# Two windowed transformer layers on eight cores: row stores moved to GpSimd, shorter waits at the seams, projection steps ahead of the scores

## The chip, the cores and the metric

The kernel runs on the 8 cores of one Trainium2 chip. Each core has its own half sequence and works alone: no core waits for another. The metric is the device time of the slowest core, in microseconds (us). The median of three runs of the kernel before is 3659.36 us.

## The reference, cut to what matters

x has 4 sequences of 8192 rows of 1024 numbers. Two blocks follow each other, both on a layer norm of x and both added to x:

```
x = x + attn(layernorm(x))      # blocks of 128 rows, causal, one head of 1024
x = x + ffn(layernorm(x))       # two layers of:
#   h = shift_token(x)          # second half of the columns comes from the row before
#   q, k, v = split(h @ wqkv);  q, k = l2norm * scale, rotary
#   x = x + local_attention(q, k, v) @ wo      # 8 heads of 64, window 512, looks one window back
#   h = layernorm(shift_token(x));  a, g = split(h @ w1 + b1)
#   x = x + (a * gelu(g)) @ w2 + b2            # 1024 -> 2 x 2730 -> 1024
```

Each core computes 4352 rows of its own plus a halo, 4992 rows or 39 blocks of 128 in all.

## The kernel before, in words

The work is written out by hand, engine by engine. `Prog.emit` (lines 54 to 65) appends an instruction to the list of one engine, so that all instructions stand in the profile under one line (L61); rows are told apart by the names of their tiles. An instruction waits only for what its `need` list names, and each engine takes its own list strictly in order. A DMA is issued by the engine in whose list it stands: SP ("sync") for most, GpSimd (POOL) for those that change the number type, ScalarE (ACT) for some weights. If a DMA has to wait for its data, everything behind it in that list waits too.

There are five phases (`build`, from line 282): `phase1` (the 128-row attention, tiles named p_), `attn` and `mlp` of layer 0 (a0_, m0_; the profile writes a_ and m_), and `attn` and `mlp` of layer 1. Between two phases stands `phase` (lines 322 to 337): every engine waits for the marks of all four compute engines, and all but TensorE also for the DMAs that are not in `early`.

Blocks go in groups of 4 (`GROUPS`; the last, group 9, has 3). `weave` (line 130) merges two lists of steps for one group: a main list, and a side list that prepares the next group, by the costs that their steps yield. `paced` (line 147) puts one step of another list after every so many.

`phase1`: `main(g)` (line 596) makes q (p_qp) and scores (p_sc) of group g, then `out_rows(g - 1)` (line 545): the output product p_yp, VectorE's scaled add into p_x, row statistics, and per block on GpSimd a normalisation into p_xf, of which there are two buffers. p_xf is stored twice: as f32 rows to `xfsp`, issued by SP (line 589), and as bf16 rows to `xfb`, issued by GpSimd (`put_rows`). Behind `out_rows` follows `load(g + 2)` (line 660): four x blocks of 512 KB, issued by SP; each waits for the normalisation of the block that had its buffer. The side list `prep(g + 1)` takes VectorE's statistics of loaded blocks; in VectorE's list they stand ahead of p_mx, the row maximum of group g's scores. In the last group all of `attn_rows(0, [0, 1])` (line 708) is put out first: eight transposing loads of `xfb` into xT, with four table loads.

`attn`: `scores(g)` (line 946) is the main list: per pair of heads the score matmuls a_sc, their mask, Exp on ACT into a_pT, and the products with v (a_av), whose division a_rd, a_ot is on VectorE. The side list `side(g + 1, g - 1)` (line 1062) has `step_q` (a projection of 8 matmuls, a_pr; one each for q, k and v of a block), `step_n` (normalisation, GpSimd), `step_r` (transposes of q and k by SP's DMA into a_qT and a_kT), and for group g - 1 `step_o`, `step_p`, `step_s` (transpose, output projection, store). Scores of group g + 1 need the a_qT of all its blocks. For the first group with scores, ga, all projections come before. After every 7 side steps of layer 0 one piece of `narrow` goes out, a GpSimd DMA that rewrites f32 weights as bf16 in DRAM. At the head of the last group stands the load of the first fifth of w1 into w1a (line 1113), and `mlp_rows` (line 395), which loads xa and takes the statistics of the first mlp group, is paced into the side list. Where block 5 (`OWN_B`) is loaded, `shifted` (line 362) puts a small multiply by a flag on VectorE that waits for that load. The first xa block of layer 0 is loaded in three pieces, of 128 half rows, 127 half rows and one.

`mlp`: `load_weights` (line 1159) issues the rest of w1 and w2 from ACT, `prep` transposes and scales, `up` (m_pu, Gelu on ACT) and `down` (m_pd) follow per group. `residual(j)` (line 1260) loads a residual block from SP and adds b2r on GpSimd; VectorE adds m_pd to it. In the last group of layer 0, between `up` and `down`, eight transposing loads and four table loads for the next attention go to SP (line 1314).

Of the kernel before, what the change touches and what calls it, by code (L numbers as in the profile page):

```python
# [154 lines left out]
class MK:  # L155
# [126 lines left out]
    def build(self):  # L282
        es = ExitStack()
        nc, p = self.nc, self.p
        with es:
# [36 lines left out]
            def phase(fn, *a):  # L322


                marks = [(s, s.count) for s in self.esem.values()]
                moved = [(s, s.count) for n, s in self.dslots.items() if n not in early]
                for e in ENGINES:
                    p.waits(e, [m for m in marks + (moved if e != "tensor" else []) if m[1] > 0])
                with ExitStack() as pes:
                    def psb(name, shape, dt=F32):  # L330
                        return pes.enter_context(nc.sbuf_tensor(name, shape, dt))

                    def pps(name, shape, dt=F32):
                        return Buf(pes.enter_context(nc.psum_tensor(name, shape, dt)).ap())
                    self.sb = psb
                    self.ps = pps
                    fn(*a)
# [87 lines left out]
    def attn_rows(self, b_lo, groups, need):  # L425

        srcb, toks = (self.xfb, self.xfb_tok) if b_lo == 0 else (self.xlb, self.xlb_tok)
        for g in groups:
            for j in range(4 * g, 4 * g + 4):
                T = self.xT[j % 8]  # L430
                T.full = self.turned(T.t.rearrange("p (g w) -> p g w", g=8), srcb[j * 128:(j + 1) * 128, :],
                                     f"xt{j % 8}", list(need) + T.free + toks[j] + (toks[j - 1] if j > b_lo else []))
                if j - b_lo < 4:
                    t = self.tabr[j - b_lo]
                    t.full = self.dma("sync", t.t, self.inp["tab"][j * 128:(j + 1) * 128, :], f"tb{j - b_lo}",
                                      need=list(need) + t.free)

    def phase1(self):  # L440
# [104 lines left out]
        def out_rows(g):  # L545
# [38 lines left out]
            for i, j in enumerate(blocks):  # L584
# [4 lines left out]
                self.xf_tok[j] = dma("sync", self.xfsp[j * 128:(j + 1) * 128, :], f.t[:], f"sf{j % 2}",  # L589
# [115 lines left out]
        for g in range(NG):  # L705
            side = prep(g + 1) if g + 1 < NG else iter(())
            if g == NG - 1:
                self.attn_rows(0, [0, 1], [rel[-1]])
            weave(main(g), 17 + (9 if g else 0), side, 4 * 1250.0)
# [5 lines left out]
    def attn(self, li, b_lo, q_lo, src, src_tok, dst, dst_tok, m_next):  # L715
# [346 lines left out]
        def side(gq, gp):  # L1062
# [27 lines left out]
            for c in paced(itertools.chain(*seq), pieces, 7):  # L1090
                yield c
# [3 lines left out]
        jobs = [("w1", 0, 2), ("w1", 0, 3), ("w2", 0, 0), ("w2", 0, 1)] if li == 0 else []  # L1095
# [9 lines left out]
        for g in range(ga, NG):  # L1105
# [4 lines left out]
            if g == NG - 1:  # L1110

                done = [(self.esem[e], self.esem[e].count) for e in ("tensor", "gpsimd")]
                self.w1a_tok = self.load_w1("sync", li, 0, self.w1a[:].rearrange("p (g n) -> p g n", g=8), done)
# [7 lines left out]
            if g == NG - 1:  # L1121
                beside = paced(beside, self.mlp_rows(m_next, 0), 1)
            weave(scores(g), m_cost, beside, s_cost)
            if g == NG - 1:
                for _ in beside:
                    pass
# [10 lines left out]
    def mlp(self, li, m, dst, dst_tok):  # L1137
# [15 lines left out]
               dma("sync", b1c[:], self.inp["b1pc"][li], "c2"),  # L1153
               dma("sync", b2r[:], self.inp["b2r"][li], "c3")]
# [105 lines left out]
        def residual(j):  # L1260
# [4 lines left out]
            b.full = op("gpsimd", "tensor_tensor", b.t[:], b.t[:], b2r[:], ALU.add, need=[ld] + t_c)  # L1265
# [40 lines left out]
        def both(gi):  # L1306
# [3 lines left out]
            if ahead:  # L1310
# [3 lines left out]
                self.attn_rows(b_lo, [1, 2], up_done)  # L1314
            for _ in down(gi):
                yield 1
# [9 lines left out]
        load_weights(())  # L1326
        for _ in prep(0):
            pass
        z.append(op("vector", "memset", h3_of(21, 0, 512), 0.0))
        if skip:  # L1330
            z.append(op("vector", "memset", sap(h3.t, 0, [[512, 16], [1, skip]]), 0.0))
            z.append(op("vector", "memset", sap(wide, 13312, [[512, 5], [1, skip]]), 0.0))
# [98 lines left out]
```

How the kernel before makes its waits and increments, by code:

```python
        def fn(h, meth=meth, args=args, kw=kw, inc=inc, incn=incn):  # L60
            ins = getattr(h, meth)(*args, **kw)
            if inc is not None:
                ins.then_inc(inc.h, incn)
# [3 lines left out]
    def wait(self, eng, tok):  # L67
        if tok is None:
            return
        sem, val = tok
        wm = self._wm[eng]
        if wm.get(id(sem), -1) >= val:
            return
        wm[id(sem)] = val
        self.ops[eng].append(lambda h, s=sem.h, v=val: h.wait_ge(s, v))
```

## Time and profile before

| what | value |
|---|---|
| runs, us | 3648.88, 3659.36, 4114.47 |
| median, us | 3659.36 |
| the profiled execution's own time, us | 3661.82 |
| its span on the slowest core (core 0), us | 3660.3 |
| spans of the eight cores, us | 3614.6 to 3660.3 |
| TensorE busy, us (share of the span) | 3215.1 (88%) |
| VectorE, ScalarE, GpSimd busy, us | 1260.4, 869.9, 1084.1 |
| moved by DMA | 428.68 MB, mean 117 GB/s |

Busy TensorE time includes matmuls at half clock, so 88% is not 88% of its peak. The rows below are of core 0. In a timeline each line gives start (us), length (us), engine, line, operation, tiles written and read, count, and in brackets the idle time of that engine before it and what ended it. PEclk is the granted clock as a share of the full one, 2.4 GHz; 0.50 is 1.2 GHz.

### The profile page before, as it was taken

Reading aid. Unit: us, or ns where it says so; the run is one execution under the profiler, and the core shown is the slowest. Engines: PE = TensorE matmul, PEld = TensorE weight load, DVE = VectorE, ACT = ScalarE, POOL = GpSimd, SP = SyncE. Lnnn points to the kernel's source line nnn. Section 1 sums busy time; section 2 is a strip of 40 time slices with the busy share of each in tenths; the row PEclk is TensorE's granted clock in tenths of the full one; section 3 lists DMA queues with packets and bytes.
Section 4 is the critical chain, followed back from the end, with each engine's and each line's share of the span. In section 5 each row is a group of like instructions: output and inputs, shape, how many; then the busy total and the mean of one; then the engine's idle time right before and its main releaser. Section 6 shows DMA issues by size and latency. Waiting matters only on the chain.

```text
span 3660.3 us, 53064 instructions; the slowest of 8 cores (3614.6 to 3660.3 us)
## 1 busy us (share of the span) xinstructions
PE 3215.1 (88%) x19394; PEld 1566.1 (43%) x19394; DVE 1260.4 (34%) x2239; ACT 869.9 (24%) x1324; POOL 1084.1 (30%) x977
## 2 busy tenths in 40 slices
PE   6877785798944999999999968999479999999998
PEld 2433442344422544444444524444234444444445
DVE  2355543444422223222222224445222223222221
ACT  1211112555630111111111114666211111111111
POOL 4255535444310222222222124444111221212212
PEclk9998997899977999999999988999789999999999
DMA  9644477788557343444333254564552121221211
GB/s 162 144 139 148 150 195 137 137 170 169 138 140 222 84 92 85 99 102 93 86 76 81 61 129 99 155 161 132 190 198 87 64 75 61 84 87 65 74 51 65
DMA packets 341328, 428.68 MB, mean 117 GB/s; under 512 B 208594, under 2 KB 243666, under 8 KB 340050
## 3 DMA queue, kind: packets, MB, share of 16 engines
q1 hardware_dynamic: 290098, 324.61, 30.9%
q0 software_dynamic: 38512, 70.27, 12.5%
q10 hardware_dynamic: 12464, 30.41, 2.5%
q8 instruction: 160, 2.62, 0.3%
q14 instruction: 94, 0.77, 0.1%
HBM read 298.06 MB, written 167.77 MB: 127 GB/s over the span
## 4 chain that ended last, share of the span: by engine, by line
PE 72%; DMA 10%; DVE 4%; POOL 4%; issue 3%; SPq 3%; ACTq 2%; ACT 2%; DVEq 0%; POOLq 0%
PE m_pu L61 34%; PE m_pd L61 17%; PE a_pr L61 10%; PE p_yp L61 4%; PE a_sc L61 4%; SPq L61 3%; DMA p_x<-xin 2%; ACTq L61 2%; DMA a_qT<-a_qn 2%; PE a_av L61 1%; DVE p_st L61 1%; DMA swo<-fwo 1%; POOL a_t L61 1%; DMA xfb<-p_xf 1%; ACT a_pT L61 1%
## 5 line engine op out<-in xcount | busy, mean ns | idle before, releaser
L61 PE MATMUL m_pu<-wA,m_w1b 128*128 128x512 bf16 (+3 forms) x4752 | 981.2, 367 | 0.0
L61 PEld LDWEIGHTS m_pu<-wA,m_w1b 128*128 128x128 bf16 x4752 | 462.6, 98 | 491.6
L61 ACT ACTIVATE wA<-m_pu,m_b1c 128x512 bf16<-128x512 f32 (+5 forms) x396 | 262.5, 663 | 1632.3 <-PE m_pu L61 1515.0
L61 PE MATMUL m_pd<-m_w,m_h 128*128 128x512 bf16 x2208 | 508.4, 380 | 13.7 <-DVE m_xr L61 13.7
L61 PE MATMUL a_pr<-wA,w1a 128*128 128x512 bf16 x1744 | 446.4, 399 | 28.3 <-DVE a_t L61 15.4
L61 ACT ACTIVATE a_pT<-a_sc,a_nb 128x1024 bf16<-128x1024 f32 (+1 forms) x344 | 364.1, 1101 | 318.7 <-PE a_sc L61 318.7
L61 DVE SCALAR_TENSOR_TENSOR m_h<-m_pu,m_b1c,wA 128x512 bf16<-128x512 f32 (+3 forms) x288 | 207.4, 721 | 658.7 <-ACT wA L61 658.7
L61 PE MATMUL m_pu<-wA,w1a 128*128 128x512 bf16 (+3 forms) x1440 | 305.1, 374 | 27.1 <-DVE m_h L61 25.3
L61 PEld LDWEIGHTS m_pd<-m_w,m_h 128*128 128x128 bf16 x2208 | 214.2, 98 | 262.7 <-issue 17.4
L61 POOL TENSOR_TENSOR m_xr<-m_xr,m_b2r 128x1024 f32<-128x1024 f32 x69 | 162.0, 2349 | 505.5 <-DMA m_xr<-xbsp 357.6
L61 DVE TENSOR_TENSOR a_t<-a_pr,a_tm 128x512 f32<-128x512 f32 x288 | 185.5, 687 | 365.8 <-ACT a_sq L61 309.5
L61 POOL TENSOR_TENSOR mrs<-mrs,mhalf 128x1 f32<-128x1 f32 x69 | 39.3, 570 | 788.3 <-DVE mrs L61 724.3
L61 PEld LDWEIGHTS a_pr<-wA,w1a 128*128 128x128 bf16 x1744 | 166.8, 102 | 202.1 <-issue 68.1
L61 DVE TENSOR_TENSOR m_xr<-m_pd,m_xr 128x512 f32<-128x512 f32 x138 | 95.3, 691 | 448.7 <-PE m_pd L61 427.2
L61 PEld LDWEIGHTS m_pu<-wA,w1a 128*128 128x128 bf16 x1440 | 142.8, 99 | 186.7 <-issue 38.2
L61 PE MATMUL a_sc<-a_qT,a_kT 64*128 64x384 bf16 (+3 forms) x1104 | 122.0, 312 | 107.9 <-DMA a_qT<-a_qn 88.8
L61 PE MATMUL m_pd<-m_w,wA 128*128 128x512 bf16 x828 | 201.2, 379 | 0.0
L61 PE MATMUL p_yp<-p_wvo,p_uT 128*128 128x512 bf16 x624 | 155.9, 406 | 29.9 <-DVE p_x L61 29.0
L61 PE MATMUL a_av<-a_vw,a_pT 128*128 128x65 bf16 x2720 | 125.3, 194 | 60.9 <-DVE a_ot L61 60.6
L61 POOL TENSOR_TENSOR a_qn<-a_t,a_nr 128x1024 bf16<-128x1024 f32 (+1 forms) x74 | 137.3, 1856 | 133.5 <-ACT a_nr L61 127.3
L61 PE MATMUL a_pr<-wA,a_oT 128*128 128x512 bf16 x560 | 148.2, 397 | 31.1 <-DMA a_oT<-a_ot 31.1
L61 POOL TENSOR_TENSOR a_t<-a_t 128x1024 f32<-128x1024 f32 (+1 forms) x74 | 169.6, 2292 | 0.0
(94 smaller groups left out, 2715.5 us busy)
## 6 DMA issues: line engine op xcount, KB each, us to landing
p_x<-xin SPq DMA_DIRECT2D x39, 512.0 KB, 9.7
xfsp<-p_xf SPq DMA_DIRECT2D x39, 512.0 KB, 2.8
a_xr<-xfsp SPq DMA_DIRECT2D x35, 512.0 KB, 6.9
xasp<-a_xr SPq DMA_DIRECT2D x35, 512.0 KB, 3.4
m_xr<-xasp SPq DMA_DIRECT2D x35, 512.0 KB, 5.9
xlsp<-m_xr SPq DMA_DIRECT2D x35, 512.0 KB, 2.9
a_xr<-xlsp SPq DMA_DIRECT2D x35, 512.0 KB, 6.5
xbsp<-a_xr SPq DMA_DIRECT2D x35, 512.0 KB, 2.9
```

What stands on the lines that cost most here:

```text
L61: ins = getattr(h, meth)(*args, **kw)
```

## The change

In `phase`, TensorE waits for VectorE and ScalarE only. In `phase1`, the f32 row store to `xfsp` is issued by GpSimd, ahead of the bf16 store of the same rows. `attn_rows` becomes a list of eight steps, paced one to two steps into the last group's `main` and, in `mlp`, into the last `down`. In `attn`, the first fifth of layer 0's w1 is rewritten as bf16 with the other pieces, one piece goes out after 6 side steps instead of 7, the first side steps (9 for group ga, 4 for each later one) are put out before a group's scores, w1a is loaded by ACT after the last group's scores, and the first two xa loads stand at the head of the last group. In `mlp`, VectorE's scaling no longer waits for b2r, and the clearing of the padding is done by GpSimd ahead of `prep(0)`.

```diff
             def phase(fn, *a):
-                marks = [(s, s.count) for s in self.esem.values()]
+                marks = {e: (s, s.count) for e, s in self.esem.items()}
                 moved = [(s, s.count) for n, s in self.dslots.items() if n not in early]
                 for e in ENGINES:
-                    p.waits(e, [m for m in marks + (moved if e != "tensor" else []) if m[1] > 0])
+                    over = list(marks.values()) + moved
+                    p.waits(e, [m for m in ([marks["vector"], marks["scalar"]] if e == "tensor" else over) if m[1] > 0])
...
     def attn_rows(self, b_lo, groups, need):
...
+                yield 1
...
         def out_rows(g):
...
-                self.xf_tok[j] = dma("sync", self.xfsp[j * 128:(j + 1) * 128, :], f.t[:], f"sf{j % 2}",
+                self.xf_tok[j] = dma("gpsimd", self.xfsp[j * 128:(j + 1) * 128, :], f.t[:], f"sf{j % 2}",
                                      need=[a])
...
-            if g == NG - 1:
-                self.attn_rows(0, [0, 1], [rel[-1]])
-            weave(main(g), 17 + (9 if g else 0), side, 4 * 1250.0)
+            ahead = self.attn_rows(0, [0, 1], [rel[-1]]) if g == NG - 1 else iter(())
+            weave(paced(main(g), ahead, 2), 17 + (9 if g else 0), side, 4 * 1250.0)
...
-            for c in paced(itertools.chain(*seq), pieces, 7):
+            for c in paced(itertools.chain(*seq), pieces, 6):
...
-        jobs = [("w1", 0, 2), ("w1", 0, 3), ("w2", 0, 0), ("w2", 0, 1)] if li == 0 else []
+        jobs = [("w1", 0, 0), ("w1", 0, 2), ("w1", 0, 3), ("w2", 0, 0), ("w2", 0, 1)] if li == 0 else []
...
-                self.w1a_tok = self.load_w1("sync", li, 0, self.w1a[:].rearrange("p (g n) -> p g n", g=8), done)
+                w1_due = done
...
             if g == NG - 1:
-                beside = paced(beside, self.mlp_rows(m_next, 0), 1)
+                rows = self.mlp_rows(m_next, 0)
+                next(rows)
+                next(rows)
+                beside = paced(beside, rows, 1)
+            for c in itertools.islice(beside, 9 if g == ga else 4):
+                s_cost -= c
             weave(scores(g), m_cost, beside, s_cost)
             if g == NG - 1:
-                for _ in beside:
-                    pass
+                self.w1a_tok = self.load_w1("scalar", li, 0, self.w1a[:].rearrange("p (g n) -> p g n", g=8), w1_due)
...
-               dma("sync", b1c[:], self.inp["b1pc"][li], "c2"),
-               dma("sync", b2r[:], self.inp["b2r"][li], "c3")]
+               dma("sync", b1c[:], self.inp["b1pc"][li], "c2")]
+        t_b2 = dma("sync", b2r[:], self.inp["b2r"][li], "c3")
...
-            b.full = op("gpsimd", "tensor_tensor", b.t[:], b.t[:], b2r[:], ALU.add, need=[ld] + t_c)
+            b.full = op("gpsimd", "tensor_tensor", b.t[:], b.t[:], b2r[:], ALU.add, need=[ld, t_b2])
...
-                self.attn_rows(b_lo, [1, 2], up_done)
-            for _ in down(gi):
+            rows = self.attn_rows(b_lo, [1, 2], up_done) if ahead else iter(())
+            for _ in paced(down(gi), rows, 2):
                 yield 1
...
         load_weights(())
+        z.append(op("gpsimd", "memset", h3_of(21, 0, 512), 0.0))
+        if skip:
+            z.append(op("gpsimd", "memset", sap(h3.t, 0, [[512, 16], [1, skip]]), 0.0))
+            z.append(op("gpsimd", "memset", sap(wide, 13312, [[512, 5], [1, skip]]), 0.0))
         for _ in prep(0):
             pass
-        z.append(op("vector", "memset", h3_of(21, 0, 512), 0.0))
-        if skip:
-            z.append(op("vector", "memset", sap(h3.t, 0, [[512, 16], [1, skip]]), 0.0))
-            z.append(op("vector", "memset", sap(wide, 13312, [[512, 5], [1, skip]]), 0.0))
```

## Rows read from the trace of the kernel before

**Rows 1.** Busy us by stage: PE, PEld, DVE, ACT, POOL; then PEclk, DMA share, GB/s

```profile
116.00:552.00 436.00, 348.95 (x2115) 176.12 (x2114) 222.97 (x414) 77.02 (x181) 200.19 (x169) 0.91 0.53 159
552.00:1117.00 565.00, 424.85 (x3648) 213.39 (x3648) 230.24 (x430) 262.66 (x367) 230.50 (x223) 0.87 0.71 149
1117.00:2157.00 1040.00, 987.88 (x4908) 471.19 (x4908) 280.04 (x467) 132.58 (x199) 203.67 (x228) 0.97 0.41 100
```

**Rows 2.** Who waited for whom: total us, times, longest, whole span

```profile
PE p_yp L61 <- DVE p_x L61: 29.0, 9, 6.1
PE a_sc L61 <- DMA a_qT<-a_qn: 88.8, 15, 19.6
```

**Rows 3.** The same view, TensorE, attention of layer 1 alone

```profile
PE a_sc L61 <- DMA a_qT<-a_qn: 30.0, 7, 10.8
```

**Rows 4.** Timeline of TensorE, one group of phase 1

```profile
234.96 3.62 PE L61 MATMUL p_yp<-p_wvo,p_uT 128*128 128x512 bf16 x16
243.69 7.38 PE L61 MATMUL p_yp<-p_wvo,p_uT 128*128 128x512 bf16 x24 [5.12 <-DVE p_x L61]
```

**Rows 5.** Timelines of SP, POOL and DVE, the same group

```profile
224.06 2.99 SPq L61 DMA_DIRECT2D p_x<-xin  x4
219.85 1.19 POOL L61 TENSOR_SCALAR p_xf<-p_x,p_nm,p_rs 128x1024 f32<-128x1024 f32 x1 [2.23 <-DMA xfb<-p_xf]
224.11 0.73 POOL L61 DMA_DIRECT2D xfb<-p_xf  x1 [0.54 <-POOL p_xf L61]
239.58 0.69 DVE L61 TENSOR_REDUCE p_mx<-p_sc 128x4 f32<-128x512 f32 x1
```

**Rows 6.** DMA issues of the page: size, median us to landing

```profile
p_x<-xin SPq DMA_DIRECT2D x39, 512.0 KB, 9.7
m_xr<-xasp SPq DMA_DIRECT2D x35, 512.0 KB, 5.9
```

**Rows 7.** Timelines of PE and ACT at the seam from phase 1 to attention 0

```profile
561.12 7.39 PE L61 MATMUL a_pr<-wA,w1a 128*128 128x512 bf16 x24 [11.56 <-POOL p_xf L61]
573.10 16.85 PE L61 MATMUL a_pr<-wA,w1a 128*128 128x512 bf16 x64 [4.59 <-DVE a_t L61]
566.50 0.60 ACT L61 ACTIVATE a_sq<-a_pr 128x512 f32<-128x512 f32 x1 [31.47 <-DMA xfb<-p_xf]
```

**Rows 8.** Timeline of TensorE, heads of attention groups

```profile
626.37 1.04 PE L61 MATMUL a_sc<-a_qT,a_kT 64*128 64x512 bf16 x4 [19.60 <-DMA a_qT<-a_qn]
...
730.29 1.04 PE L61 MATMUL a_sc<-a_qT,a_kT 64*128 64x512 bf16 x4 [7.68 <-DMA a_qT<-a_qn]
...
2483.10 0.61 PE L61 MATMUL a_sc<-a_qT,a_kT 64*128 64x512 bf16 x4 [2.23 <-DMA a_qT<-a_qn]
...
2484.04 4.23 PE L61 MATMUL a_pr<-wA,w1a 128*128 128x512 bf16 x12
```

**Rows 9.** Timeline of TensorE, the last group of attention 0

```profile
1066.05 1.26 PE L61 MATMUL a_av<-a_vw,a_pT 128*128 128x65 bf16 x20 [34.63 <-DVE a_ot L61]
```

**Rows 10.** The chain that ended last, last groups of both attentions: start, us, what

```profile
1030.45 21.79 SPq L61
1052.28 10.63 DMA xa<-xasp
...
2578.42 13.34 DMA xa<-xbsp
```

**Rows 11.** Busy time, clock, DMA share and GB/s during that xa load

```profile
1056.00:1058.00 2.00, 0.00 (x0) 0.00 (x0) 0.00 (x0) 0.00 (x0) 0.00 (x0) 0.50 0.07 25
```

**Rows 12.** Timelines of ACT and PE at the start of mlp 0

```profile
1118.22 43.27 ACTq L61 DMA_DIRECT2D m_w<-sw  x2
1164.55 10.40 PE L61 MATMUL m_pu<-wA,w1a 128*128 128x386 bf16 x48 [15.07 <-DVE m_h L61]
```

**Rows 13.** Timelines of PE and SP at the end of mlp 0

```profile
2144.10 6.06 PE L61 MATMUL m_pd<-m_w,m_h 128*128 128x512 bf16 x16 [13.68 <-DVE m_xr L61]
2135.19 0.42 SPq L61 DMA_DIRECT2D m_xr<-xasp  x1
```

## The prediction

> **What bounds the kernel now.** I read the busy times by stage first. In the mlp stage TensorE has 988 of 1040 us; in phase 1 it has 349 of 436 and in attention 0 425 of 565, and there the granted clock is 0.91 and 0.87 instead of 1 [rows 1]. No other engine comes near its stage's length, so TensorE bounds the mlps, and elsewhere it is stopped again and again, after which it runs a while at 1.2 GHz. The waits name the stops. TensorE stood 29.0 us for VectorE's p_x in phase 1, nine times, and 88.8 us for a_qT in the two attentions, fifteen times [rows 2]. The timelines and the chain then show the single long stops: 34.6 us in attention 0's last group [rows 9], 13.7 at the end of mlp 0 [rows 13], 15.1 at the start of mlp 0 [rows 12]. The change touches each of these places. Every sum below is made against the profiled execution, 3661.8 us; it lies 2.5 above the median of the runs, which I neglect.
>
> **Phase 1, the row stores.** In the group shown TensorE does 16 matmuls of p_yp, waits 5.12 us, and does 24 in 7.38 [rows 4]. At the 0.226 us each of the first 16, 24 take 5.4, so the half clock behind the stop costs another 2.0. The wait ends with p_x, which needs p_mx, and p_mx starts at 239.58 [rows 5], though the scores were done when p_yp started at 234.96: ahead of p_mx in VectorE's list are the statistics of four x blocks, whose loads SP issued only from 224.06 on, together, behind the last f32 store [rows 5]. With those stores off SP, each load goes as soon as its own block is normalised. The price is on GpSimd: one issue more per block, of 0.73 us and the 0.54 ahead of it [rows 5]. The third and fourth normalisations wait for the stores of the first two (2.23 us at the third now), and these now have f32 rows ahead of them in one queue. Adding it up, I get the four normalisations' ends at about 214, 217, 223 and 226.5 instead of 214, 216, 221 and 223.6. So three loads go 10, 7 and 2 us earlier and the fourth, now the last of four issues that end at 227.05, at the same time, but no longer in a bunch. In the bunch a load takes 9.7 us (median), a lone one of the same size 5.9 [rows 6]. The fourth then lands between 232.4 and 236.2, 1.5 us of statistics follow, and p_mx starts between 235.3 and 237.9: 1.7 to 4.3 us earlier. Eight groups have this wait with 3.5 us on average; a part of about 1 us stays in any case, for p_mx, Exp and the division are longer than the 3.6 us of p_yp. I take 2.3 for each, 18, and the clock's 2.0 for a little under half of them, 7: 25 us. Bounds: 0, if the loads are held by the transfers, and 38. What is late next is still the fourth load.
>
> What is behind the new wait: GpSimd's bf16 store and its next normalisation, and nobody but the loads waits for those.
>
> (A rule speaks against this edit. The Trainium skill, page "DMA: Bandwidth & Descriptors", section "Issuing engines are not separate DMA queues", says that all issuers share the same 16 engines and that another issuer saves only the sequencer's time for issuing. By it the sum would lose these 25 us. I weigh it as a rival below.)
>
> **Seam from phase 1 to attention 0.** TensorE no longer waits for GpSimd's last p_xf, 11.56 us [rows 7]. That is worth nothing: it fills the three buffers of a_pr with 24 matmuls and then waits for VectorE anyway, 4.59 us now [rows 7], longer then. The other engines start when the last store has landed, ACT at 566.5 [rows 7], and the three f32 stores on GpSimd come ahead of it: 3 x 1.27 = 3.8 us, of which I take 3 (bounds 0 and 6), a loss. The eight transposing loads, now one per two steps, stand in SP's list between stores that nobody awaits before the seam: 0.
>
> **First group with scores (ga).** TensorE waits 19.6 us for a_qT in layer 0 [rows 8] and 10.8 in layer 1 [rows 3]. Nine steps are four projections, 32 matmuls, 7 us at 0.226; both waits hold them, their inputs were loaded long before, and the work is missing from the group afterwards. 14 us together (bounds 10 and 16).
>
> **The other heads.** Four steps hold 12 matmuls, 2.7 us. Of the 88.8 us, 58.4 are left without these two heads, over 13. Eight heads are like that at 2483.10: 2.23 us idle, and then 12 matmuls in 4.23 us, 1.5 more than 2.7 [rows 8]. The 12 now cover the wait, and with it the fall of the clock: 3.7 each, 29.8. This is tight, since the cover is 2.7 and the wait 2.2 to 2.7. The other five look like 730.29, 7.68 us [rows 8]: I take 2.7 off each, and no clock. But four of these lie in layer 0 while the weights are rewritten, where the DMA share over the attention is 0.71 [rows 1]; eight pieces more and one per 6 steps make that 17% denser, 1 us each. 13.5 - 4 = 9.5. Together 39 (bounds 10, if the chain to a_qT only moves with the work, and 55).
>
> **Last group.** In attention 0 TensorE stands 34.6 us [rows 9] because VectorE waits, ahead of the division of a_av, for the xa load of block 5. SP issues it only at 1052.28, after standing 21.8 us, and it lands 10.6 later [rows 10]. In that time the DMA share is 0.07, 1 of 16 engines, and 25 GB/s [rows 11]: that is the piece of 127 half rows, 254 KB, 10.2 us on one engine, and it only moves when the converting w1a load is through. Without w1a in front, this piece runs from about 1033 to 1043.5 and block 5 lands at about 1045 instead of 1063. The second block's statistics, 1.6 us, now stand ahead of the division as well: 16 us gained (bounds 10 and 24). In layer 1 no such piece exists; the xa load takes 13.3 us [rows 10] behind w1a on the same queue. A lone load takes 5.9 [rows 6], so 7.4 less at most; less 1.6 for the statistics and 1 for the residual loads ahead: 4.7. The w1a load goes to the tail, beside the last transposes of a_oT. What a loaded DMA does to a transpose is the difference of the two heads, 7.68 - 2.23 = 5.4; between 0 and that I take 2.5 at each tail: -5. Waiting behind it on ACT is nothing before the seam.
>
> **Start of the mlps.** VectorE no longer waits for b2r, and the clearing goes to GpSimd, idle there. TensorE would begin m_pu earlier. But its long wait comes after 32 of these matmuls, for m_h, hence for Gelu, and ACT stands 43.27 us in issuing the w2 loads [rows 12]; that is not touched. 0 in both layers (bounds 0 and 5).
>
> **End of mlp 0.** The second residual load is issued at 2135.19, behind all eight transposes, and the stop is 13.68 us, with 16 matmuls in 6.06 instead of 3.62 behind it [rows 13]. Paced, it goes behind one transpose, some 20 us earlier, and the stop and its 2.4 us of clock vanish. The third goes behind four, about 2130, and with 5.9 us of landing [rows 6] and the add is there before the last matmul at 2140.7. 15.5 us (bounds 12 and 16).
>
> Sum: 25 - 3 + 14 + 39 (29.8 + 9.5) + 16 + 4.7 - 5 + 15.5 = 106. 3661.8 - 106 gives 3555 us, 2.9% less.
>
> **Rivals.**
> Phase 1 gives nothing. For it: in the group's store and load stretch the loads and both stores of a group are 5 MB whoever issues them, and the p_x landings of 9.7 us [rows 6] may come from that alone. Against it: SP's loads visibly start in one bunch after the last normalisation. 3661.8 - 81 = 3581.
> The heads give nothing: a_qT moves back with the earlier work, or the denser pieces eat it. For it: four heads of layer 0 are long because of transfers. Against it: at the quiet heads 2.7 of cover meets 2.2. 3661.8 - 67 = 3595.
> Slower: the two normalisations that wait for stores. Both stores of a block are in one queue now. If its landing grows by d, the fourth load goes 2d later than I count, in 8 groups, 16 d, in a stage where nothing hides it. From d = 5.1 us on, 16 d eats the 81 us of the rest; at 8 us the time is 3661.8 - 81 + 128 = 3709. For it: the third normalisation waits 2.23 us already [rows 5]. Against it: now the fourth does not wait at all.
>
> **How the numbers follow.** Forecast 0.64, phase 1 nothing 0.17, heads nothing 0.14, slower 0.05. The forecast's own range is 3520 to 3590. I predict 3555; low 3508 takes the upper bounds of phase 1, heads and last groups nearly together, high 3618 nearly both of the first two rivals at once. About what can be told from no change is 2%, that is 3586. Of the forecast 0.59 lies below that, of the first rival 0.11, of the second 0.04: faster 0.74. The last rival gives 0.03 for slower, the rest 0.23 is within 2%.
>
> **What would show it.** Right: p_yp's wait for p_x near 1 to 2 us and its 24 matmuls near 5.4; quiet a_sc heads without an a_qT wait and PEclk near 1 there; a_av's stop near 18 us in attention 0; no stop in m_pd at the end of mlp 0; ACT's 43 us and the 15 us stop of m_pu unchanged. Wrong: x loads that still land when they do now; p_xf waits on GpSimd over 5 us; heads whose wait only shrinks by less than 1 us; a_oT landing more than 5 us later at the tails.

## The result and the profile after

The changed kernel takes 3607.2 us (median of three runs, 3606.45 to 3621.87); the kernel before took 3659.36. The ratio is 0.9888 with a 95% interval of 0.9866 to 0.9910. So it is faster by about 1.1%, clear of noise but not beyond the 2%. I had forecast 3555, 2.9% less; the time lies inside my range. The profiled execution after took 3607.2 us against 3661.8 before: 54.6 less, half of the 106 that my sum took off it. Executions in which the cores of one die ran at a lower granted clock, such as that of 4114.47 us, are left out of the ratios, and of the one stage reading that rests on such an execution (best_part) only the other die's cores are used.

The spans of two cores after, core 6 being now the slowest and core 0 the one of the rows ahead of the prediction:

```profile
core 0: 3589.4 us, clock 0.953
...
core 6: 3605.6 us, clock 0.951
```

Core 0 won 71 us, core 6 (3650.8 us before) only 45. One core says little, so from here on I take means over the eight cores. Each stage is cut at events that TensorE's timeline shows in every core; "forecast" is my sum, put on the same cuts. In what follows the stretch of an attention runs from its first a_sc to its last a_av, its tail from there to its last a_pr.

| from ... to | before | after | change | forecast |
|---|---|---|---|---|
| start ... end of the last p_yp (phase 1) | 538.4 | 530.6 | -7.8 | -25 |
| ... first a_sc of attention 0 | 74.7 | 76.6 | +1.9 | in the next row |
| ... last a_av of attention 0 | 469.2 | 450.2 | -19.0 | -37.9 for both rows |
| ... last a_pr of attention 0 (tail) | 14.1 | 19.9 | +5.7 | +2.5 |
| ... last m_pu of mlp 0 | 995.1 | 994.5 | -0.6 | 0 |
| ... last m_pd of mlp 0 | 43.3 | 28.6 | -14.8 | -15.5 |
| ... first a_sc of attention 1 | 45.0 | 48.3 | +3.3 | in the next row |
| ... last a_av of attention 1 | 428.9 | 397.6 | -31.3 | -32.9 for both rows |
| ... last a_pr of attention 1 (tail) | 14.5 | 20.5 | +6.0 | +2.5 |
| ... last m_pd of mlp 1 | 1003.0 | 1004.2 | +1.3 | 0 |

The sum is -55. Some 17 us are missing in phase 1, 21 in attention 0, 5 in attention 1 and 7 in the tails. The waits of TensorE on core 0, whole span, show where:

```profile
PE a_pr L61 <- DMA a_oT<-a_ot: 71.5, 17, 12.4
...
PE a_sc L61 <- DMA a_qT<-a_qn: 20.1, 5, 9.8
PE p_yp L61 <- DVE p_x L61: 18.9, 10, 3.6
```

The wait for a_qT, 88.8 us before [rows 2], is down to 20.1, as meant. But a wait for a_oT, which the rows ahead of the prediction don't show, now leads the list.

**Phase 1.** The group of [rows 4, 5] after, from the timelines of GpSimd, SP, VectorE and TensorE on core 0:

```profile
215.24 0.56 POOL L61 DMA_DIRECT2D xfsp<-p_xf  x1 [0.56 <-POOL p_xf L61]
218.78 1.19 POOL L61 TENSOR_SCALAR p_xf<-p_x,p_nm,p_rs 128x1024 f32<-128x1024 f32 x1 [2.25 <-DMA xfb<-p_xf]
224.07 1.19 POOL L61 TENSOR_SCALAR p_xf<-p_x,p_nm,p_rs 128x1024 f32<-128x1024 f32 x1 [2.27 <-DMA xfb<-p_xf]
214.77 10.90 SPq L61 DMA_DIRECT2D p_x<-xin  x3
233.98 0.69 DVE L61 TENSOR_REDUCE p_mx<-p_sc 128x4 f32<-128x512 f32 x1
238.10 5.34 PE L61 MATMUL p_yp<-p_wvo,p_uT 128*128 128x512 bf16 x24 [2.60 <-DVE p_x L61]
```

The loads now go one by one, the first at 211.59 and the other three from 214.77 to 225.67, and p_mx starts 4.1 us after the scores began (229.9), where it was 6.6: 2.5 earlier, a little more than the 2.3 I took. TensorE waits 2.60 instead of 5.12, and its 24 matmuls take 5.34 us, 0.22 each. But the third and the fourth normalisation both wait now, and in the next group TensorE still waits 3.10 us, and the 24 take 7.03 again:

```profile
283.11 7.03 PE L61 MATMUL p_yp<-p_wvo,p_uT 128*128 128x512 bf16 x24 [3.10 <-DVE p_x L61]
```

**Attention.** In attention 1 the heads of groups run as I wrote: the wait for a_qT fell from 21.9 us in 6.9 waits to 6.3 in 2.1. In attention 0 the group behind ga keeps its wait (10.59 us before, 9.78 after, core 0). Each of the next three groups has lost its a_qT wait and got two a_oT waits instead, one at its first output product, one at its last. The total for a_oT on core 0 before, in the same stretch, and then one such group after (TensorE):

```profile
PE a_pr L61 <- DMA a_oT<-a_ot: 8.2, 2, 4.9
```

```profile
733.94 1.07 PE L61 MATMUL a_pr<-wA,a_oT 128*128 128x512 bf16 x4 [3.12 <-DMA a_oT<-a_ot]
...
755.20 1.84 PE L61 MATMUL a_pr<-wA,a_oT 128*128 128x512 bf16 x4 [3.24 <-DMA a_oT<-a_ot]
```

Behind the second one 4 matmuls take 1.84 us, which take 1.03 in a group without a stop. Over the whole stretch and all cores, a_qT (without ga's) fell from 36.2 to 10.2 us and a_oT rose from 9.2 (2.9 times) to 35.2 (9.9 times): exchanged, not removed.

**Last group of attention 0**, TensorE, SP and VectorE:

```profile
1024.66 1.26 PE L61 MATMUL a_av<-a_vw,a_pT 128*128 128x65 bf16 x20 [21.20 <-DVE a_ot L61]
1037.52 1.49 PE L61 MATMUL a_pr<-wA,a_oT 128*128 128x512 bf16 x3 [9.99 <-DMA a_oT<-a_ot]
1001.26 31.56 SPq L61 DMA_DIRECT2D xa<-xasp  x7
1033.01 11.01 SPq L61 DMA_TRANSPOSE a_oT<-a_ot  x3
1028.16 1.29 DVE L61 BATCH_NORM_STATS2 mst<-xa 128x6 f32<-128x512 f32 x2 [3.65 <-DMA xa<-xasp]
1030.30 1.29 DVE L61 BATCH_NORM_STATS2 mst<-xa 128x6 f32<-128x512 f32 x2 [0.28 <-DMA xa<-xasp]
1032.40 0.42 DVE L61 TENSOR_TENSOR a_ot<-a_av,a_rd 128x256 bf16<-128x256 f32 x1
```

The stop of a_av is 21.20 instead of 34.63 [rows 9] (I said near 18), but a stop of 9.99 for a_oT follows it. The transposes stand in SP's list behind seven xa issues that take 31.56 us, but that is not what holds them: they need the last division of a_ot, which VectorE does only at 1032.40, behind the statistics of two more xa blocks that wait for their loads. It ends at 1032.82, and SP issues the first transpose at 1033.01. On all eight cores the issue comes 0.1 to 0.2 us after that division.

**Ends and starts.** At the end of mlp 0 the stop of 13.68 [rows 13] is gone. At the start of mlp 0 ACT still stands 43.06 us in issuing w2, and the stop of m_pu behind it grew from 15.07 [rows 12] to 21.65, by as much as m_pu starts earlier:

```profile
1085.72 43.06 ACTq L61 DMA_DIRECT2D m_w<-sw  x2
1132.13 8.04 PE L61 MATMUL m_pu<-wA,w1a 128*128 128x386 bf16 x32 [21.65 <-DVE m_h L61]
```

At the tail of attention 0 TensorE waits 12.36 us for a_oT where the timeline of before has 5.58 (before, then after):

```profile
1105.09 5.04 PE L61 MATMUL a_pr<-wA,a_oT 128*128 128x512 bf16 x16 [5.58 <-DMA a_oT<-a_ot]
```

```profile
1072.78 5.05 PE L61 MATMUL a_pr<-wA,a_oT 128*128 128x512 bf16 x15 [12.36 <-DMA a_oT<-a_ot]
```

### The profile page after: what moved, and what is told of

Same layout as the page of the kernel before. It is cut to its first block, busy times and chain, and to the rows that moved or that the text cites. A ratio compares the mean times of both kernels' runs of the same rounds, so it can differ in the third digit from the quotient of the medians.

```text
span 3605.6 us, 52688 instructions; the slowest of 8 cores (3567.0 to 3605.6 us)
## 1 busy us (share of the span) xinstructions
PE 3184.3 (88%) x19055; PEld 1570.4 (44%) x19394; DVE 1260.6 (35%) x2235; ACT 865.8 (24%) x1324; POOL 1110.8 (31%) x1027
## 3 DMA queue, kind: packets, MB, share of 16 engines
q0 software_dynamic: 44240, 90.72, 14.1%
## 4 chain that ended last, share of the span: by engine, by line
PE 74%; DMA 10%; DVE 3%; issue 3%; POOL 3%; ACT 3%; ACTq 2%; SPq 1%; DVEq 0%; POOLq 0%
PE m_pu L61 35%; PE m_pd L61 17%; PE a_pr L61 11%; PE a_sc L61 4%; PE p_yp L61 4%; DMA a_oT<-a_ot 2%; ACTq L61 2%; ACT a_pT L61 2%; PE a_av L61 2%; DMA p_x<-xin 2%; DMA xfb<-p_xf 1%; DMA swo<-fwo 1%; SPq L61 1%; DVE p_st L61 1%; DMA wA<-WkT 1%
## 5 line engine op out<-in xcount | busy, mean ns | idle before, releaser
L61 PE MATMUL a_pr<-wA,w1a 128*128 128x512 bf16 x1647 | 409.6, 390 | 52.0 <-DVE a_t L61 42.3
L61 PE MATMUL m_pu<-wA,w1a 128*128 128x512 bf16 (+3 forms) x1410 | 304.6, 375 | 35.0 <-DVE m_h L61 31.3
L61 PE MATMUL p_yp<-p_wvo,p_uT 128*128 128x512 bf16 x605 | 148.5, 397 | 25.1 <-DVE p_x L61 23.2
L61 PEld LDWEIGHTS a_av<-a_vw,a_pT 128*128 128x128 bf16 x2720 | 117.5, 99 | 102.3 <-issue 52.6
```

The lines of the kernel that those rows point to most:

```text
L61: ins = getattr(h, meth)(*args, **kw)
```

## The experiments

All edits are against the changed kernel, and stage times are means over eight cores, unless it says otherwise. "Ratio" is against the kernel before.

**store_back: the f32 store on SP again.**

```diff
-                self.xf_tok[j] = dma("gpsimd", self.xfsp[j * 128:(j + 1) * 128, :], f.t[:], f"sf{j % 2}",
+                self.xf_tok[j] = dma("sync", self.xfsp[j * 128:(j + 1) * 128, :], f.t[:], f"sf{j % 2}",
```

> The changed kernel with the f32 row store of phase 1 back on SP. Numbers are means over the eight cores from the timelines of TensorE. Theory A (the store on GpSimd did help, but by a third of the forecast, because the third and fourth normalisation now wait 4.1 us per group for stores instead of 1.2): the end of the last p_yp goes from 530.6 back to about 538, p_mx starts 2.2 us after the scores instead of 1.4, the eight transposing loads and the seam stay as they are, total 7 to 8 us above the changed kernel, 3614. Rival (the store does nothing, the 8 us are the spread between cores, which is 20 us): 530.6 within 3 us, total 3607 within 5.

Measured: the last p_yp ends at 535.4, 4.8 later than in the changed kernel; p_yp waits 20.9 us for p_x instead of 17.6 (16.5 to 17.1 in the three other kernels of this series). In seven other kernels below that leave phase 1 as it is in the changed one, the last p_yp ends at 528.4 to 530.2. Ratio 0.9873 (0.9841 to 0.9905), not to be told from the changed kernel's. So the store is worth 5 to 7 us in phase 1, and I can't show it in the total. Why so little is in the landing times on core 0 in phase 1, first of the changed kernel, then of this one (issuer, count, size, median us):

```profile
xfsp<-p_xf POOLq DMA_DIRECT2D x39, 512.0 KB, 6.2
p_x<-xin SPq DMA_DIRECT2D x31, 512.0 KB, 6.2
xfb<-p_xf POOLq DMA_DIRECT2D x39, 256.0 KB, 6.9
```

```profile
xfsp<-p_xf SPq DMA_DIRECT2D x39, 512.0 KB, 2.7
p_x<-xin SPq DMA_DIRECT2D x30, 512.0 KB, 7.9
xfb<-p_xf POOLq DMA_DIRECT2D x39, 256.0 KB, 3.7
```

The loads land sooner, but both stores take about twice as long, and two buffers of p_xf wait for them. Two things changed for the stores: they share GpSimd's queue, and SP now issues an x load of 512 KB half a microsecond ahead of each pair (214.77 and 215.24 in the group above). No run separates the two. (The rule of the Trainium skill that I weighed in the prediction, page "DMA: Bandwidth & Descriptors", section "Issuing engines are not separate DMA queues", would have left nothing of the gain. The measurement lies between: some 5 of 25 us.)

**xf4: four buffers for p_xf.**

```diff
-        xfo = [Buf(sb(f"p_xf{i}", [128, D])) for i in range(2)]
+        xfo = [Buf(sb(f"p_xf{i}", [128, D])) for i in range(2)] + [Buf(b.t) for b in self.xa]
...
-                b, f = xr[j % 12], xfo[j % 2]
+                b, f = xr[j % 12], xfo[j % 4]
...
```

> The changed kernel with four buffers for p_xf instead of two (the two more are the xa buffers, idle in phase 1). Means over the eight cores. Theory A (the fourth x load of a group is late because the third and fourth normalisation wait 4.1 us per group for row stores to land): these waits vanish, p_mx starts with the end of the scores instead of 1.4 us later in groups 3 to 9, the waits of p_yp for p_x fall from 17.6 to about 9 us, and the last p_yp ends at about 519 instead of 530.6; total 3607 - 11 = 3596. Rival (what bounds phase 1 is the transfer of 5 MB per group whoever waits; the loads only land later after their issue): last p_yp at 527 or more, total 3603 to 3610.

Measured: last p_yp at 518.8, p_yp's waits 7.8 us; ratio 0.9838 (0.9809 to 0.9866). The wait list of GpSimd in phase 1 holds no store any more, where the changed kernel had this row:

```profile
POOL p_xf L61 <- DMA xfb<-p_xf: 33.8, 15, 5.4
```

This is what theory A said, and it settles phase 1: the buffers, not the transfers, kept the fourth load late.

**no_ahead: no steps ahead of the scores.**

```diff
-            for c in itertools.islice(beside, 9 if g == ga else 4):
-                s_cost -= c
```

> The changed kernel without the side steps that are put out before a group's scores. Theory A (in layer 0 the waits for a_oT, 35.5 us instead of 9.2, come from DMA engines that the denser rewriting of weights keeps busy; the steps ahead merely uncover them): the waits for a_qT come back, about 15 us in attention 1 and 25 or more in attention 0, while a_oT in attention 0 stays above 20 us; from the last m_pd of mlp 0 to the last a_av of attention 1 it takes 470 instead of 446, from the last p_yp to the last a_av of attention 0 540 instead of 527; total 3607 + 37 = 3644. Rival (the steps ahead themselves put the output projections closer behind their transposes): a_oT in attention 0 falls to 9 to 12 us in about three waits, attention 0 takes 530, total 3635.

Measured: first a_sc to last a_av 462.2 instead of 450.2 in attention 0 and 423.8 instead of 397.6 in attention 1; the stretches ahead of the first a_sc unchanged (76.9, 48.6). Ratio 0.9962 (0.9945 to 0.9980). So the steps are worth 26.2 us in attention 1 and 12.0 in attention 0. The totals fit theory A; a_oT in attention 0 fell to 12.1 us in 4.2 waits, which is the rival's number. Neither theory had it whole. The 26.2 and the 12.0 are net of a loss at the last group: without the steps ahead the wait for a_oT behind the a_av stop is 6.2 and 6.1 us (attention 0 and 1), with them 9.8 and 10.2. In no_ahead VectorE does the last division 1.51 us after the one before it, ahead of the two blocks' statistics (core 0):

```profile
1044.38 0.18 DVE L61 RECIPROCAL a_rd<-a_av 128x4 f32<-128x4 f32 x1 [1.51 <-PE a_av L61]
1046.63 1.29 DVE L61 BATCH_NORM_STATS2 mst<-xa 128x6 f32<-128x512 f32 x2 [1.54 <-DMA xa<-xasp]
```

`mlp_rows` is paced one to one into the side steps, so four side steps put ahead of the scores bring the statistics forward in VectorE's list too.

**fewer_pieces: the rewriting as sparse as before.**

```diff
-            for c in paced(itertools.chain(*seq), pieces, 6):
+            for c in paced(itertools.chain(*seq), pieces, 7):
...
-        jobs = [("w1", 0, 0), ("w1", 0, 2), ("w1", 0, 3), ("w2", 0, 0), ("w2", 0, 1)] if li == 0 else []
+        jobs = [("w1", 0, 2), ("w1", 0, 3), ("w2", 0, 0), ("w2", 0, 1)] if li == 0 else []
```

> The changed kernel with the rewriting of weights as before: one piece after 7 side steps, and the first fifth of layer 0's w1 not rewritten, so that w1a of layer 0 is loaded with conversion by GpSimd, at its new place behind the last group's scores. Theory A (denser rewriting makes the a_oT waits of attention 0): a_oT waits before the last a_av fall from 35.5 to 20 or less, and the stretch from the first a_sc to the last a_av of attention 0 from 450.2 to about 440. The tail of attention 0 and the start of mlp 0 suffer from the f32 load of w1a (5.2 MB): 5 to 15 us. Rival (the wait has only moved from a_qT to the next transpose, whatever the density): a_oT stays above 30 us and the stretch at 448 to 452.

Measured: a_oT 35.1 us, stretch 451.3; theory A falls, it is not the denser pace. A surprise: with w1a of layer 0 loaded by GpSimd at the same place in the program, the tail takes 15.5 us instead of 19.9, and nothing is paid later. The place is the same, the time is not: on core 0 GpSimd issues this load 31 us before the last a_av, and it lands before the tail begins; ACT, whose list has the Exps of the last scores first, issues it 5 us before. Ratio 0.9849 (0.9833 to 0.9865).

**no_pieces: no rewriting in attention 0 at all.** w1 and w2 of layer 0 are loaded with conversion by GpSimd.

```diff
-        jobs = [("w1", 0, 0), ("w1", 0, 2), ("w1", 0, 3), ("w2", 0, 0), ("w2", 0, 1)] if li == 0 else []
+        jobs = []
...
```

> The changed kernel without any rewriting of layer 0's w1 and w2 in attention 0; mlp 0 loads these weights from f32 with conversion by GpSimd instead, so its start and the total say nothing. Theory A (transfers: in layer 0 the DMA engines are busy with the pieces and a transpose a_oT takes 3.8 us to land instead of 2.4, whatever their exact density): a_oT waits before the last a_av fall from 35.5 to 15 or less (attention 1 has 13.7), the stretch from the first a_sc to the last a_av from 450.2 to 405 to 415. Rival (SP's list: 12 loads at the head of a group take 20 us to issue, ahead of a_oT): a_oT stays at 25 or more and the stretch at 435 or more.

Measured: stretch 422.4 (-27.8), a_oT 21.1 us in 5.2 waits: nearer to theory A than to the rival, though not all the way. The same waits on core 0 in the changed kernel, then here, in the stretch from first a_sc to last a_av:

```profile
PE a_pr L61 <- DMA a_oT<-a_ot: 33.0, 10, 10.0
PE a_av L61 <- DVE a_ot L61: 24.4, 4, 21.2
PE a_sc L61 <- DMA a_qT<-a_qn: 12.9, 2, 9.8
```

```profile
PE a_av L61 <- DVE a_ot L61: 23.4, 4, 20.2
PE a_pr L61 <- DMA a_oT<-a_ot: 19.9, 5, 9.8
...
PE a_sc L61 <- DMA a_qT<-a_qn: 5.3, 2, 4.6
```

Of the 19.9 two waits of the last group make 16.2 (9.8 and 6.4); the 9.8 is the wait for the last division again, and the 6.4 is for a transpose that took 13.1 us to land beside the converting load of w1a. An a_oT transpose lands in 2.5 us instead of 3.8 (medians, core 0, the changed kernel first):

```profile
a_oT<-a_ot SPq DMA_TRANSPOSE x28, 3.8
```

```profile
a_oT<-a_ot SPq DMA_TRANSPOSE x28, 2.5
```

At the seven a_oT waits of the changed kernel in the groups behind ga (core 0) the transpose landed 5.2 to 6.7 us after its issue; at the three of no_pieces outside the end of the last group, 2.4 to 3.5. The total fell too, in one run to 3568.5 us. From its first to its last m_pu, mlp 0 takes 11.9 us more (26.7 us of waits for weights are new, 19 us of waiting for m_h are gone), but its first m_pu comes 8.1 us sooner after the last a_pr, the way into attention 0 is 6.6 shorter and the tail 4.4.

**np_no_ahead: no pieces and no steps ahead** (the edits of no_pieces and no_ahead together).

> The kernel without pieces in attention 0 (the run before of that kind), and also without the side steps ahead of a group's scores. With the pieces the steps ahead were worth 12.0 us in attention 0 (first a_sc to last a_av, 462.2 against 450.2). Theory A (they cover the same a_qT wait in both layers, but the transfers of the pieces turn what they save into waits for a_oT): without pieces the steps ahead are worth 20 to 27 us in attention 0 as in attention 1 (26.2), so the stretch is 443 to 450 here against 422.4 with the steps. Rival (layer 0 simply has less to save): 430 to 437. Attention 1 is 424 in both.

Measured: 452.6 in attention 0, 422.1 in attention 1; one run, 3608.7 us. Without pieces the steps ahead are worth 30.2 us in attention 0 (452.6 to 422.4), with pieces 12.0. This is the run that decides: layer 0 had as much to save as layer 1, and the pieces took 18 us of it. That they did so by their transfers, and not by the time that GpSimd spends in issuing them, is read from the transposes, which SP issues and which land later.

**loads_spread and oT4.** In the first, group g + 2's loads go out one block per 8 side steps; in the second, a_oT has four buffers.

```diff
-                if g + 2 < NG:
-                    load(g + 2)
...
+            beside = paced(beside, later, 8)
```

> The changed kernel with the four transposing loads and four table loads of group g + 2 put one block after every 8 side steps, instead of all at the head of a group ahead of the first a_oT in SP's list. Theory A (transfers): a_oT waits in attention 0 stay above 25 us and the stretch from first a_sc to last a_av at 445 to 452; total 3607 within 6. Rival (SP's list): the waits of the first a_oT of each group vanish, some 15 us of the 35.5, and the stretch takes 435 to 440; total 3593. Attention 1 stays at 398 in both.

Measured: attention 0 takes 13.7 us more (463.9), a_oT 46.6 us; ratio 0.9897 (0.9879 to 0.9916). Both expectations are wrong: spreading the loads makes it worse. That a transposing load now stands between the short transposes all the time may be why; it was not tested.

```diff
-        oT = [Buf(sb(pfx + f"oT{i}", [128, 512], BF16)) for i in range(2)]
+        oT = [Buf(sb(pfx + f"oT{i}", [128, 512], BF16)) for i in range(4)]
...
```

> The changed kernel with four buffers for a_oT instead of two. With two, the fourth transpose of a group is issued only when the second block's output product is done, and lands 6 us later. If the buffers make the wait: the a_oT wait at the end of each group of attention 0 vanishes, 35.5 becomes about 20 us, and the stretch from first a_sc to last a_av goes from 450 to 440; the two tails shorten by 2 to 4 us each; total 3607 - 16 = 3591. Rival (the transposes are late by traffic and by the stores ahead of them in SP's list, not by the buffers): a_oT stays above 30, tails at 20, total 3607 within 6.

Measured: a_oT 22.0 us, and a_qT 22.0 instead of 10.2; stretch 448.6. The wait moved back to where it came from. Tails -0.2 and -1.8; ratio 0.9846 (0.9826 to 0.9866).

**w1a_head_sp: w1a at the head of the last group, on SP.**

```diff
+                self.w1a_tok = self.load_w1("sync", li, 0, self.w1a[:].rearrange("p (g n) -> p g n", g=8), w1_due)
...
-                self.w1a_tok = self.load_w1("scalar", li, 0, self.w1a[:].rearrange("p (g n) -> p g n", g=8), w1_due)
```

> The changed kernel with the w1a load of both layers back at the head of the last group and on SP, behind the first two xa loads. Theory A (the w1a load beside the last transposes makes the tails longer): from the last a_av to the last a_pr it takes 14 us again instead of 19.9 in attention 0 and 20.5 in attention 1; the third xa load, now behind w1a, lands some 8 us later, which the last group can partly hide: the stretch up to the last a_av grows by 0 to 8 us in each layer. Total between 3595 and 3611. Rival (the tails are longer for another reason, the order of the last side steps): 19 to 21 us at both tails, total 3607 to 3620.

Measured: tails 15.1 and 15.7 (-4.7, -4.8); the stretches ahead of them +5.4 and +1.5; ratio 0.9855 (0.9825 to 0.9886). Theory A holds: in the tail of attention 0 (core 0) the first two of the three transposes land in 11.0 and 9.9 us beside w1a and in 5.6 and 4.2 here, the residual loads in 11.0 and 5.6 (medians). DMA issues of the tail in the changed kernel, then in this one:

```profile
w1a<-sw ACTq DMA_DIRECT2D x1, 2560.0 KB, 14.3
...
a_xr<-xfsp SPq DMA_DIRECT2D x3, 512.0 KB, 11.0
a_oT<-a_ot SPq DMA_TRANSPOSE x3, 9.9
```

```profile
a_xr<-xfsp SPq DMA_DIRECT2D x3, 512.0 KB, 5.6
a_oT<-a_ot SPq DMA_TRANSPOSE x4, 3.3
```

So the new place of w1a gains 0.7 us in attention 0 and costs 3.3 in attention 1. The a_av stop here is 23.8 us (23.0 to 25.2), against 21.5 in the changed kernel: most of its fall from 34.6 comes from the other edits at this place (w1a's rewriting and the xa loads in front), not from where w1a stands.

**best1, best_w1a_pool, best_part: what was found, put together.** best1 has the edits of no_pieces and xf4, in layer 1 that of w1a_head_sp, and:

```diff
-                t_w2.append(dma("scalar", w2[:].rearrange("p (g n) -> p g n", g=NCH)[:, k * 11:(k + 1) * 11, :],
+                t_w2.append(dma("sync" if done else "gpsimd", w2[:].rearrange("p (g n) -> p g n", g=NCH)[:, k * 11:(k + 1) * 11, :],
```

> No pieces in attention 0, four buffers for p_xf, in layer 1 the w1a load at the head of the last group on SP, and w2 of layer 1 issued by SP instead of ACT. If the terms measured alone add up: 11.9 us less in phase 1, 4.8 less at the tail of attention 1 and about 3 of it lost before it. For w2: if ACT's issuing of w2 is what makes m_pu wait for m_h at the start of mlp 1 (11.3 us; gone in mlp 0 where GpSimd loads the weights), this wait vanishes; if it only moves to a wait for weights, it becomes 8 to 15 us of m_pu or m_pd waiting for m_w or m_w1b. Slowest core: 3568 - 12 - 2 - 10 = 3544.

Measured: ratio 0.9717 (0.9701 to 0.9732). Phase 1 -12.2, attention 0 -29.0, tail of attention 1 -4.9. But mlp 1 takes 3.1 us more (4.8 from its first m_pu on): Gelu starts in time, and then m_h is late all the same (m_pu waits 16.0 us for it, against 11.3). On core 0 VectorE's wait list shows the new reason, statistics of the next group's xa, which stand ahead of m_h and whose load SP issues behind w2:

```profile
DVE mst L61 <- DMA xa<-xbsp: 17.4, 1, 17.4
```

best_w1a_pool has w1a of both layers behind the scores again, issued by GpSimd:

```diff
-                self.w1a_tok = self.load_w1("scalar", li, 0, self.w1a[:].rearrange("p (g n) -> p g n", g=8), w1_due)
+                self.w1a_tok = self.load_w1("gpsimd", li, 0, self.w1a[:].rearrange("p (g n) -> p g n", g=8), w1_due)
```

> As best1, but w1a of layer 1 at its place behind the last group's scores, issued by GpSimd instead of ACT. In layer 0 the converting load from GpSimd at this place left the tail at 15.5 us where ACT's load made it 19.9. If the issuing queue decides (GpSimd's moves more slowly beside the transposes), the tail of attention 1 is 15 to 16 us and the stretch before it 397; if it was the conversion, which takes fewer bytes of the engines per unit of time, the tail stays at 19 to 21. Total within 4 us of best1.

Measured: tail of attention 1 15.7, stretch before it 399.2. So it was not the conversion. But the load no longer lies beside the last transposes, and so the run doesn't show that GpSimd's queue spares them. First the changed kernel, where the last a_av ends at 2551.5, then this one, where it ends at 2484.4 and the load takes 10.1 us to land (core 0):

```profile
2547.13 0.37 ACTq L61 DMA_DIRECT2D w1a<-sw  x1
```

```profile
2459.69 1.02 POOL L61 DMA_DIRECT2D w1a<-sw  x1
```

GpSimd's list reaches the load 25 us before the tail, ACT's 4 us before it. No kernel had GpSimd issue it at ACT's time. Median 3545.55 us, ratio 0.9709 (0.9695 to 0.9723): 2.9% faster than the kernel before, 1.7% than the changed one, and the best of this study. mlp 1 takes 2.9 us more (4.5 from its first m_pu on), as in best1.

best_part is best1 with a part of the pieces, one after 20 steps:

```diff
-        jobs = []
+        jobs = [("w1", 0, 3), ("w2", 0, 1)] if li == 0 else []
```

> As best1, but the last fifth of layer 0's w1 and the second half of its w2 are rewritten in attention 0 all the same, 19 pieces, one after 20 side steps, instead of 46 after 6. Theory: the waits of mlp 0 for weights (12.7 us m_pu for m_w1b, 14.0 m_pd for m_w, which were loaded with conversion) fall to 10 or less together, and attention 0 gives back less than half of the 27.8 us, since only 19 of 46 pieces run: first a_sc to last a_av at 428 to 436. Total 3536 to 3546. If each piece costs the same wherever the DMA engines have room, attention 0 gives back 12 us and the total is that of best1 within 4.

Measured: 3565.9 us in one run. On cores 4 to 7 attention 0 takes 441.3 where best1 has 422.7 on the same cores, so 19 of 46 pieces cost two thirds of what all cost, and mlp 0's waits for weights fall from 26.0 us to 2.5, but m_pu waits 23.8 us for m_h again. Both expectations are missed; pieces don't pay in attention 0.

## Why the prediction was right and wrong

Of the 106 us some 51 did not come. Most of them are missing in four terms: phase 1 (17), the other heads of layer 0 (13), the last group of attention 0 (9) and the tails (7).

**Right.** End of mlp 0: -14.8 against -15.5. Last group of attention 1: -5.1 (428.9 to 423.8 in no_ahead) against -4.7. Seam from phase 1: +1.9 up to the first a_sc against +3. First groups: the nine steps' matmuls fit into the wait in both layers, as the stretches ahead of the first a_sc show, which are the same with the steps and without them; of the wait 3.6 us are left in layer 0 and nothing in layer 1. Heads of attention 1: without ga's 7.2 us (32 matmuls moved out of the stretch at 0.226 us) the steps ahead are worth 19.0 there, against 21.2 (five quiet heads at 3.7 and a long one at 2.7); the 19.0 is net of 4.1 us that the steps cost at the last group. Start of the mlps: nothing, as said, though the stop grew by what m_pu gained.

**Phase 1 (25, came to 8).** The mechanism was right, and in the group I worked out so was the size (2.5 us earlier, 2.3 taken). Two terms were mis-sized. "Eight groups have this wait with 3.5 us on average" is core 0's number. p_yp stood 29.0 us there, but 22.4 in the mean: the slowest core is slow partly because of this wait, so its rows show more to gain than the others have. And the two normalisations that wait cost more than I allowed: 4.2 us per group over all cores instead of 1.3 before (33.8 and 10.3 us over eight groups), because each store lands later. That is my last rival in a mild form: the landing of xfb grew by 3.2 us between store_back and the changed kernel, where it had to grow by 5.1 for a loss. That xf4 takes 11.8 us off phase 1 shows that this wait was the loss: with four buffers the gain is 19.6 us over the kernel before (538.4 to 518.8), not far from the 25.

**Other heads in layer 0 (17.9 of the 39: three quiet heads at 3.7, four long ones at 1.7; came to 4.8, the 12.0 of no_ahead less ga's 7.2).** The step "17% denser, 1 us each" failed. I priced the additional pieces and not those that had always been there. fewer_pieces shows that the additional ones cost nothing; no_pieces and np_no_ahead show that all of them together take 18 us of what the steps save, most of it as waits for a_oT (35.2 us with pieces, 21.1 without) and some for a_qT (10.2 and 5.0). I had the sentence in a rival ("the denser pieces eat it"), and that half came true in layer 0 alone, with another cause than density. (The 4.8 is net of the 3.6 us that the steps cost at the last group.)

**Last group of attention 0 (16, came to about 7).** No_ahead against the kernel before gives -7.0 for the stretch: the a_av stop is 12.3 us shorter there, and the waits for a_oT and a_qT are 2.9 and 2.6 longer. In the changed kernel the stop shrank by 13.1 us (34.6 to 21.5), but the wait for a_oT behind it grew from 5.1 to 9.8. The step that failed is "the second block's statistics, 1.6 us, now stand ahead of the division as well": it counts one division and two blocks. A second division follows, for the last heads of the group before, and the a_oT transposes need it. The statistics of the third and fourth block now stand ahead of it and wait for their loads; no_ahead, where they don't, has 6.2 us there. It is the path I had described, VectorE's list behind xa loads, and I had not followed it to its second division. What is left of the a_av stop is by the rows still the piece of 127 half rows: in the changed kernel too the DMA share in that time is one engine's, at 25 GB/s:

```profile
1012.00:1016.00 4.00, 0.00 (x0) 0.00 (x0) 0.00 (x0) 0.00 (x0) 0.00 (x0) 0.50 0.07 25
```

(The Trainium skill, page "DMA: Bandwidth & Descriptors", section "Why a DMA increments its semaphore by 16 and not by 1", names 127 partitions as a case that puts everything on one engine; the share of 0.07 agrees.) No run has measured it cut into 112 and 15.

**Tails (-5, came to -11.7).** I took 2.5 each with a bound of 5.4; it was 5.7 and 6.0. The mechanism was as written, the size was not. The bound came from one transpose beside the pieces; here two in a row, beside a 2.5 MB load and three residual loads, landed in 11.0 and 9.9 us, where they take 5.6 and 4.2 without w1a. I had also not asked when ACT's list reaches the load: 4 to 5 us before the tail. In fewer_pieces and best_w1a_pool, where GpSimd issues it 25 to 31 us before the tail, it has landed by then, and the tails take 15.5 and 15.7.

**Seam after mlp 0 (not in the sum, +3.3).** TensorE reaches it 15 us sooner and waits there 15.6 us for VectorE instead of 9.8. The profile names the wait; what holds the other engines was not tested.

## What to carry to other kernels

A wait that is covered uncovers the next one: before adding cover, ask which transfers make the first wait, and price all of them, not only those that the change adds. Steps that are put ahead take along what is paced into them: look at every engine's list for work that now stands in front of something awaited. When a load is handed to another engine's list, look first at when that list reaches it. Read the gain of a group from all cores, because the slowest core is the one where the wait happened to be longest. When a store moves to another queue, look at the buffers that wait for it: here two more buffers gave more than the move itself.

## What the hardware did that I had not expected

- The same 512 KB store took 2.7 us to land when SP issued it and 6.2 when GpSimd did, behind an x load that SP issues half a microsecond earlier and ahead of a second store of 256 KB that went from 3.7 to 6.9 (medians of 39, core 0). Whether the queue or the load does it is open.
- A transpose of 128 x 512 bf16 that landed in 2.4 us in a quiet moment took 9.9 and 11.0 beside a 2.5 MB load that ACT had issued and three residual loads (tail of attention 0, core 0), and 13.1 beside a converting load that GpSimd had issued (no_pieces).
- Loading 34 MB of f32 weights with conversion (padded w1 and w2, the first part in the last group of attention 0) was cheaper than rewriting most of them ahead: mlp 0 takes 11.9 us more from its first to its last m_pu and 3.8 more from the last a_pr on, the stretch of attention 0 27.8 less.
